# LSTM recurrence: where the two fp16 halves of the state are made, and the order of the products around them

## What was changed

VectorE writes the fp16 high half `hh` straight from the product of output gate and tanh of the cell, and then the same product once more in float32 into a new SBUF tile `hs`, where before it wrote the state in PSUM, scaled it into `hh` and formed the low half `hl`. GpSimd now forms `hl = hs - hh`, between its norms and splits, which are spread over the half-row steps of a tile. The state is no longer scaled by 64, nor is the input; the gates' descaling factor follows. The residual sum reads `hs`, and waits for it. TensorE does the forget gate's three input products of the next step between the high and the low state products, and the next step's input products wait for `hs` of an earlier step instead of its residual sum.

```diff
--- before.py
+++ after.py
@@ -1466,6 +1466,7 @@
         xn = n.sb("xn", [C, B, TILE])
         xh = n.sb("xh", [C, 2, B, TILE], F16)
         xl = n.sb("xl", [C, 2, B, TILE], F16)
+        hs = n.sb("hs", [C, 2, N])
         hh = n.sb("hh", [C, 2, N], F16)
         hl = n.sb("hl", [C, 2, N], F16)
         cg = n.sb("cell_gate", [C, 2, 2, N])
@@ -1488,7 +1489,7 @@
                 sp.dma_start(xin[:, k, :, :], x2_t[:, :, k * TILE:(k + 1) * TILE]).then_inc(x_in[k], 16)
                 sp.dma_start(xres[:, k, :, :], x2[:, k * SPAN:(k + 1) * SPAN]).then_inc(res_in[k], 16)
 
-        group_norm_coefficients(nc, n, stats2, coef, SA, first_loads)
+        group_norm_coefficients(nc, n, stats2, coef, 1.0, first_loads)
         with nc.Block() as block:
             @block.vector
             def _(dve):
@@ -1512,7 +1513,7 @@
         tc_ready = [n.sem(f"tc_ready{q}") for q in range(2)]
         h_done = [n.sem(f"h_done{q}") for q in range(2)]
         hh_done = [n.sem(f"hh_done{q}") for q in range(2)]
-        h_ready = [n.sem(f"h_ready{q}") for q in range(2)]
+        hl_done = [n.sem(f"hl_done{q}") for q in range(2)]
         x3_rows = n.sem("x3_rows")
         st_done = n.sem("st_done")
         stored = [n.sem(f"stored{k}") for k in range(2)]
@@ -1553,57 +1554,63 @@
 
             @block.tensor
             def _(pe):
-                def x_part(k, r, q):
+                def x_part(k, r, q, gates):
 
 
                     hi = xh[:, k, q * HALF:(q + 1) * HALF, r * W:(r + 1) * W]
                     lo = xl[:, k, q * HALF:(q + 1) * HALF, r * W:(r + 1) * W]
-                    for g in range(GATES):
+                    for g in gates:
                         w = GATE_W[g]
                         for p, (a, b) in enumerate(((wh, hi), (wh, lo), (wl, hi))):
                             nc.tensor.matmul(z[q][r % 2][:, g * N:(g + 1) * N], a[:, w, :], b,
                                              start=(g % 2 == 0 and p == 0), stop=False, skip_group_check=True)
 
-                def h_part(t, r, q, wait=True):
-
-                    def product(g, a, b):
-                        return nc.tensor.matmul(z[q][r % 2][:, g * N:(g + 1) * N], a[:, GATES + GATE_W[g], :], b[:, q, :],
-                                                start=False, stop=True, skip_group_check=True)
-
+                def h_product(r, q, g, a, b):
+                    return nc.tensor.matmul(z[q][r % 2][:, g * N:(g + 1) * N], a[:, GATES + GATE_W[g], :], b[:, q, :],
+                                            start=False, stop=True, skip_group_check=True)
+
+                def h_high(t, r, q, wait):
                     if wait:
                         pe.wait_ge(hh_done[q], t)
-                    for g in (FORGET, IN, CELL, OUT):
-                        product(g, wh, hh)
-                        product(g, wl, hh)
+                    for g in range(GATES):
+                        h_product(r, q, g, wh, hh)
+                        h_product(r, q, g, wl, hh)
+
+                def h_low(t, r, q, wait):
                     if wait:
-                        pe.wait_ge(h_ready[q], t)
-                    product(FORGET, wh, hl)
-                    product(IN, wh, hl).then_inc(z_first[q], 1)
-                    product(CELL, wh, hl)
-                    last = product(OUT, wh, hl)
-                    last.then_inc(z_second[q], 1)
+                        pe.wait_ge(hl_done[q], t)
+                    h_product(r, q, FORGET, wh, hl)
+                    h_product(r, q, IN, wh, hl).then_inc(z_first[q], 1)
+                    h_product(r, q, CELL, wh, hl)
+                    h_product(r, q, OUT, wh, hl).then_inc(z_second[q], 1)
 
                 def tile(i, k, first=False, last=False):
                     for r in range(ROWS):
                         t = i * (2 * ROWS) + (k * ROWS + r)
                         for q in range(2):
-                            h_part(t, r, q, not (first and r == 0))
-
+                            wait = not (first and r == 0)
+                            h_high(t, r, q, wait)
+                            ahead = None
                             if q == 0:
                                 if not (first and r < 2):
-                                    pe.wait_ge(x3_rows, t * 2 - 2)
-                                x_part(k, r, 1)
+                                    pe.wait_ge(h_done[1], t - 1)
+                                ahead = (k, r, 1)
                             elif r < ROWS - 1:
                                 if not (first and r == 0):
-                                    pe.wait_ge(x3_rows, t * 2 - 1)
-                                x_part(k, r + 1, 0)
+                                    pe.wait_ge(h_done[0], t)
+                                ahead = (k, r + 1, 0)
                             elif not last:
-                                pe.wait_ge(x3_rows, t * 2 - 1)
+                                pe.wait_ge(h_done[0], t)
                                 pe.wait_ge(xl_done, i * (2 * B) + (k + 2) * B)
-                                x_part(1 - k, 0, 0)
+                                ahead = (1 - k, 0, 0)
+                            if ahead is not None:
+                                x_part(*ahead, (FORGET,))
+                            h_low(t, r, q, wait)
+                            if ahead is not None:
+                                x_part(*ahead, (IN, CELL, OUT))
 
                 pe.wait_ge(xl_done, B)
-                x_part(0, 0, 0)
+                x_part(0, 0, 0, range(GATES))
                 tile(0, 0, first=True)
                 tile(0, 1)
                 with pe.Fori(1, NT // 2 - 1) as i:
@@ -1616,7 +1623,7 @@
             def _(act):
                 def gate_fn(out, q, s, g, fn):
                     return nc.scalar.activation(out, z[q][s][:, g * N:(g + 1) * N], fn,
-                                                bias=bc[:, GATE_W[g]:GATE_W[g] + 1], scale=DESCALE)
+                                                bias=bc[:, GATE_W[g]:GATE_W[g] + 1], scale=1.0 / SW)
 
                 def in_place(q, s, g):
                     return z[q][s][:, g * N:(g + 1) * N]
@@ -1671,9 +1678,6 @@
                     nc.vector.tensor_tensor(cg[:, q, 0, :], prod[:, q, 0, :], prod[:, q, 1, :],
                                             ALU.add).then_inc(c_ready[q], 1)
 
-                def state(q, s):
-                    return z[q][s][:, OUT * N:(OUT + 1) * N]
-
                 def residual(i, k, r, q, reused):
 
                     if r == 0 and q == 0:
@@ -1681,7 +1685,7 @@
                             dve.wait_ge(stored[k], i * 16)
                         dve.wait_ge(res_in[k], i * 16 + 16)
                     cols = slice(q * N, (q + 1) * N)
-                    nc.vector.tensor_tensor(xout[:, k, r, cols], state(q, r % 2), xres[:, k, r, cols],
+                    nc.vector.tensor_tensor(xout[:, k, r, cols], hs[:, q, :], xres[:, k, r, cols],
                                             ALU.add).then_inc(x3_rows, 1)
 
                 def between(i, k, r, q, first):
@@ -1696,19 +1700,16 @@
                         for q in range(2):
                             dve.wait_ge(tc_ready[q], t + 1)
                             dve.wait_ge(g_out[q], t + 1)
-                            nc.vector.tensor_tensor(state(q, s), state(q, s), tc[:, q, :],
+                            nc.vector.tensor_tensor(hh[:, q, :], z[q][s][:, OUT * N:(OUT + 1) * N], tc[:, q, :],
+                                                    ALU.mult).then_inc(hh_done[q], 1)
+                            nc.vector.tensor_tensor(hs[:, q, :], z[q][s][:, OUT * N:(OUT + 1) * N], tc[:, q, :],
                                                     ALU.mult).then_inc(h_done[q], 1)
-                            dve.wait_ge(h_done[q], t + 1)
-                            nc.vector.tensor_scalar(hh[:, q, :], state(q, s), SA, None,
-                                                    ALU.mult).then_inc(hh_done[q], 1)
-                            dve.wait_ge(hh_done[q], t + 1)
-                            nc.vector.scalar_tensor_tensor(hl[:, q, :], state(q, s), SA, hh[:, q, :],
-                                                           ALU.mult, ALU.subtract).then_inc(h_ready[q], 1)
 
                             goes_on = not (last and r == ROWS - 1 and q == 1)
                             if goes_on:
                                 products(t + q, (r + q) % 2, 1 - q)
                                 new_cell(t + q, 1 - q)
+                            dve.wait_ge(h_done[q], t + 1)
                             residual(i, k, r, q, reused)
                             if goes_on and r + q < ROWS:
                                 between(i, k, r + q, 1 - q, first)
@@ -1739,22 +1740,40 @@
                     nc.gpsimd.tensor_tensor(xl[:, k, b, :], xn[:, b, :], xh[:, k, b, :],
                                             ALU.subtract).then_inc(xl_done, 1)
 
-                def tile(i, k, started):
-
```

(48 more changed lines are left out.)

## What the kernel has to compute

```python
def step(carry, xw_t):              # xw = x @ Wx + bias, for all rows
    h, c = carry
    z = xw_t + h @ Wm
    zi, zf, zo, zg = jnp.split(z, 4, axis=-1)
    i = jax.nn.sigmoid(zi)
    f = jax.nn.sigmoid(zf)
    o = jax.nn.sigmoid(zo)
    g = jnp.tanh(zg)
    c_new = f * c + i * g
    h_new = o * jnp.tanh(c_new)
    return ((h_new, c_new), h_new)
...
x = x + _L2_conv_ref(_gn(x), L2_conv_Wix, L2_conv_Wim, ...)
```

## Where the time went without the edit

| what | value |
|---|---|
| time, median of 3 runs | 2898.95 us (2893.39 to 2904.58) |
| the profiled execution: time, span | 2904.02 us, 2902.3 us |
| LSTM stage, first input matmul to last residual sum | 1380.8 to 2207.3 us |
| 1400 to 2200 us (800 us): busy PE, DVE, ACT, POOL | 696.56, 755.21, 549.97, 238.47 us |
| granted TensorE clock, 1400 to 2200 us | 1.00 |
| there, longest waits: POOL lstm_xl for ACT lstm_xh | 494.2 us |
| ACT lstm_tanh_c for DVE lstm_cell_gate | 251.2 us |
| PEld and PE lstm_z (state products) for DVE lstm_hh | 172.7 and 94.1 us |

### One profiled run, no edit

How to read it: one execution, slowest core, us unless ns; L and a number is a source line. 1 busy time by engine, 2 the same in 40 slices (tenths; PEclk the granted TensorE clock), 3 DMA queues, 4 the chain that set the end, 5 groups by cost and what they waited for, 6 DMA issues and landing times. The chain is left out here.

```text
span 2902.3 us, 54834 instructions
## 1 busy us (share of the span) xinstructions
PE 2289.7 (79%) x18324; PEld 1595.6 (55%) x18324; DVE 2192.7 (76%) x4132; ACT 1715.9 (59%) x3213; POOL 1188.0 (41%) x1148
## 2 busy tenths in 40 slices
PE   4888877677736766763988888888885999999998
PEld 2444333232324444441776777766774777777776
DVE  7888878566624778876899999999997666666666
ACT  4887877555657766752676666666663333333333
POOL 5586774000033423335422333233321555555555
PEclk9999999799968889885999999999998999999999
DMA  8787744899933756647232233332333323222221
GB/s 296 224 252 217 221 133 123 307 375 357 354 105 103 258 185 220 232 147 247 102 131 106 111 130 130 130 109 110 128 116 114 108 94 108 94 105 98 101 102 51
DMA packets 286230, 481.28 MB, mean 166 GB/s; under 512 B 16434, under 2 KB 150082, under 8 KB 273858
## 3 DMA queue, kind: packets, MB, share of 16 engines
q1 hardware_dynamic: 152626, 412.72, 40.3%
q10 hardware_dynamic: 133520, 67.51, 8.0%
HBM read 292.34 MB, written 168.95 MB: 159 GB/s over the span
## 5 line engine op out<-in xcount | busy, mean ns | idle before, releaser
L1739 POOL TENSOR_TENSOR lstm_xl<-lstm_xn,lstm_xh 128x512 f16<-128x512 f32 x128 | 154.0, 1204 | 503.3 <-ACT lstm_xh L1628 503.3
L1618 ACT ACTIVATE lstm_z<-lstm_z,lstm_bias 128x256 f32<-128x256 f32 x768 | 320.1, 441 | 8.4 <-PE lstm_z L1570 8.4
L1570 PE MATMUL lstm_z<-lstm_hh,lstm_wh 128*128 128x256 f16 x1024 | 240.8, 276 | 104.0 <-DVE lstm_hh L1702 94.5
L569 PE MATMUL dw_gate<-dw_xe,dw_v 128*64 128x512 f16 x768 | 211.0, 413 | 107.0 <-DVE dw_xo L742 49.6
L1564 PE MATMUL lstm_z<-lstm_xh,lstm_wh 128*128 128x256 f16 x1024 | 279.7, 273 | 13.7 <-POOL lstm_xl L1739 13.7
L1564 PE MATMUL lstm_z<-lstm_xl,lstm_wh 128*128 128x256 f16 x1024 | 279.7, 273 | 0.0
L1564 PE MATMUL lstm_z<-lstm_xh,lstm_wl 128*128 128x256 f16 x1024 | 279.7, 273 | 0.0
L1073 POOL TENSOR_TENSOR tri_xl<-tri_xn,tri_xh 128x512 f32 x128 | 156.7, 1224 | 273.8 <-ACT tri_xn L1215 273.7
L1644 ACT ACTIVATE lstm_tanh_c<-lstm_cell_gate 128x256 f32<-128x256 f32 x256 | 106.7, 417 | 255.0 <-DVE lstm_cell_gate L1671 254.8
L1570 PE MATMUL lstm_z<-lstm_hh,lstm_wl 128*128 128x256 f16 x1024 | 238.2, 273 | 0.0
L569 PE MATMUL dw_gate<-dw_xo,dw_v 128*64 128x512 f16 x768 | 211.3, 414 | 0.0
(11 more groups left out here) (293 smaller groups left out, 7818.0 us busy)
## 6 DMA issues: line engine op xcount, KB each, us to landing
dw_xq<-in_x_quads_dram SPq DMA_DIRECT2D x32, 1152.0 KB, 7.6
hf<-dw_bt ACTq DMA_DIRECT2D x64, 512.0 KB, 3.9
mix_hin<-hf SPq DMA_DIRECT2D x64, 512.0 KB, 6.0
mix_xin<-in_x_mix_dram SPq DMA_DIRECT2D x64, 512.0 KB, 7.1
tri_xin<-x SPq DMA_DIRECT2D x64, 512.0 KB, 3.4
tri_xr<-x SPq DMA_DIRECT2D x64, 512.0 KB, 4.2
x<-tri_xo SPq DMA_DIRECT2D x64, 512.0 KB, 3.2
lstm_xin<-x SPq DMA_DIRECT2D x32, 1024.0 KB, 8.8
```

The costliest lines, as they stand in the source:

```text
L569: last = nc.tensor.matmul(ps[u][half, :], v[:, s, wt, u, dc, kern, :], tile[:, s, hl, u, :, :, dc:dc + SK].rearrange("p b r k -> p (b r) k ...
L1570: return nc.tensor.matmul(z[q][r % 2][:, g * N:(g + 1) * N], a[:, GATES + GATE_W[g], :], b[:, q, :], start=False, stop=True, skip_group_ch ...
L1618: return nc.scalar.activation(out, z[q][s][:, g * N:(g + 1) * N], fn, bias=bc[:, GATE_W[g]:GATE_W[g] + 1], scale=DESCALE)
L1739: nc.gpsimd.tensor_tensor(xl[:, k, b, :], xn[:, b, :], xh[:, k, b, :], ALU.subtract).then_inc(xl_done, 1)
```

## A guess before measuring

TensorE was to bound LSTM steps without statistics (2.75 us), VectorE those with them (3.0): 2.87 us on average instead of 3.21, over 256 steps 87 us saved, 2899 - 87 = 2812 us, range 2780 to 2855.

## Measured

The edit cost 6.9% of the run time.

The changed kernel takes 3100.66 us (3095.12 to 3105.15) against 2901.76 us before, over 4 runs each: ratio 1.0689, interval 1.0666 to 1.0712. It is 199 us slower where 87 us of gain were forecast. The profiled execution spans 3098.3 us.

The account below looks back on a forecast made before the run.

Parts of the forecast that it names:

- 87 us of gain: LSTM stage, 256 half-row steps: each falls from 3.21 to 2.87 us, taking the kernel from 2899 to 2812 us.
- 2.62 us of matmuls a step: TensorE in the LSTM stage: 24 matmuls a step at 0.109 us each.
- small waits: TensorE in steps without statistics: added to 2.62 us of matmuls, they make a step of, say, 2.75 us.
- steps with statistics: LSTM half-row steps in rows with statistics: VectorE stays the limit, at about 3.0 us a step, from 3.54.
- collisions of the sum of the cell: VectorE's cell sum, usually 0.42 us, took 1.31 once while GpSimd was normalising; already in the 3.54, may hit more often.
- steps without statistics: LSTM half-row steps in rows without statistics: TensorE becomes the limit, at about 2.75 us a step, from 2.88.
- VectorE's removed operation and the earlier high half: LSTM state: low half (0.42 us) goes to GpSimd, high half comes about 0.46 us earlier; VectorE's work falls about 0.46 a step.
- the way to a slower kernel that the forecast named: GpSimd's low half comes late behind norms and splits, adding 0.6 us to each step: about 2966 us; slower given 0.04.
- 2.87 us a step: LSTM stage: average of 2.75 us without and 3.0 us with statistics, against 3.21 before.
- the forecast's own sum: VectorE's work in a step with statistics: 3.54 us falls by about 0.46 to 3.08.

## Review

### Why the prediction was wrong

**The main cause: the input's last split came too late, once a tile.** A split is the subtraction on GpSimd that makes the fp16 low half of the next tile's input; a tile has four rows, so eight half-row steps and four splits, and TensorE needs all four before the next tile's first input products. The forecast gave TensorE 2.62 us of matmuls a step "and small waits", and had no term for a wait for a split. That is the step that failed: the wait was 4.85 us, once a tile, at the tile's edge. Before, GpSimd did the splits in a tile's first four half-row steps, each right behind the high half of the input that ScalarE makes in that step. These lines of the timeline of the kernel before show the last split of a tile ended at 1807.37 us, before the steps with statistics, the norms of the tile after next already following, and the next tile's first split at 1822.07.

```profile
1800.37 1.22 POOL L1739 TENSOR_TENSOR lstm_xl<-lstm_xn,lstm_xh 128x512 f16<-128x512 f32 x1 [2.97 <-ACT lstm_xh L1628]
...
1800.49 0.41 DVE L1684 TENSOR_TENSOR lstm_xout<-lstm_z,lstm_xres 128x256 f32<-128x256 f32 x1
...
1806.15 1.22 POOL L1739 TENSOR_TENSOR lstm_xl<-lstm_xn,lstm_xh 128x512 f16<-128x512 f32 x1 [1.67 <-ACT lstm_xh L1628]
...
1808.63 3.19 POOL L1732 TENSOR_SCALAR lstm_xn<-lstm_xin,lstm_coef 128x512 f32<-128x512 f32 x4 [1.26 <-DMA lstm_xin<-x]
...
1822.07 1.16 POOL L1739 TENSOR_TENSOR lstm_xl<-lstm_xn,lstm_xh 128x512 f16<-128x512 f32 x1 [10.26 <-ACT lstm_xh L1628]
```

The change moved the splits to the fourth to seventh half-row step of the tile, each behind a low half of the state in GpSimd's order of work, the last one behind the low half of the tile's last step but one. That low half needs the state, which needs gates and VectorE; so TensorE, which should run the other half's products meanwhile, stood for 4.85 us, and the two halves no longer overlapped. One step took 7.24 us where its neighbours took 3.65, and matmuls after the standstill ran 0.21 us apart instead of 0.109, at a granted clock of 0.50. With the input's low half of each tile's first row taken from zeros, so that nothing waited there, the kernel took 2929.39 us instead of 3100.66: 171 us, of which about 155 are shorter steps and 12 an earlier start of the stage. With the splits two steps earlier and the rest unchanged it took 2853.71 us, against 2901.27 before; so what costs is not that low halves stand in GpSimd's queue, but how late the splits stand in it. With the splits left late, but TensorE's wait put behind the state products again, it still took 3084.47 us.

**The second cause: the collisions were mis-sized.** The forecast counted only collisions of the sum of the cell, as they were in the kernel before; that they might come more often it said without a price. It put the longest one, 1.31 us at 1822.19, down to GpSimd's normalising. But the norms had ended at 1811.82; the line of 1822.07 above shows that it was a split. And it overlooked that the residual sum's first operand moved from PSUM to SBUF. In the lines above the old residual sum takes 0.41 us beside a split; the new one took 1.37, in three steps of eight, and with the edge's wait gone in four. Reading that operand from PSUM again, with the number and place of VectorE's and GpSimd's operations the same and the edge's wait away in both kernels, took the time from 2929.39 to 2823.84 us: 105 us, 0.41 us a step. The sum of the cell itself changed little on average, 575 ns before and 613 in the changed kernel, but its collisions with norms now lie in the steps without statistics, at 0.78 us instead of 0.42; that was read from the traces, not tested alone.

**What held.** Without the edge's wait and the residual's collisions the kernel took 2823.84 us, 77 us below the kernel before, where 87 were forecast (with a part of the input's low half and of the stored value left out, at equal numbers of operations; some 7 us of the 77 are that its first state came at 1381.8 and not at 1388.6 us, as no split was waited for). VectorE's removed operation and the earlier high half are worth about what was forecast where VectorE sets the step: three of the four steps with statistics took 3.24 us before, less 0.46 is 2.78, and with both causes removed they took 2.72. The low half on GpSimd is covered by the eight high and three input products: in the changed kernel TensorE waited for it once, 0.4 us. So the way to a slower kernel that the forecast named, a low half late by 0.6 us in each step, did not happen, though its ingredients, GpSimd's order and the splits, were the right ones: the forecast asked what the splits would do to the low half, and not what the low half would do to the splits.

**What was mis-assigned.** That the kernel with both causes removed came so near to the forecast, 2.91 us a step for 2.87, is in part luck: the steps of one kind came out longer than forecast and those of the other shorter. Steps without statistics were to be TensorE's, at 2.75 us. Three of four took 3.08, in the changed kernel and in the one with both causes removed alike, and that is 0.2 us longer than before. The trace shows a chain there through VectorE and ScalarE: the cell's sum, its tanh, the other half's gates, the product, the next sum, with 0.78 us for the sum instead of 0.42; that this chain sets the step is read from the trace, not tested. Steps with statistics were to be VectorE's, at 3.0, although the forecast's own sum gave 3.08; without the residual's collisions three of four took 2.72. That sum began from 3.54 us for such a step, worked out as if all other steps took 2.88: in the trace of the kernel before one of those four takes about 3.8, the one with the 1.31 us sum, and the steps with statistics 3.34 on average.

Of the 199 us, 171 are the split's and 105 the residual sum's, against 77 gained by the idea. The three are differences between neighbours in one row of kernels, so they are bound to add up; in another order the shares could differ.

### What to carry to other kernels

An operation that is put in an engine's queue makes everything behind it in that queue wait for its inputs too; ask of each operation there who needs it, and by when, and not only whether the engine has idle time (GpSimd was busy 238 of 800 us here). Here it was enough to move four operations a tile forward by two half-row steps: 3100.66 to 2853.71 us. And when an operand moves from PSUM to SBUF, count the inputs that VectorE reads from SBUF and look at what GpSimd does at that moment.

### What the runs showed of the hardware

A VectorE sum with two SBUF inputs stands while a GpSimd operation on SBUF that began first runs: 1.37 us beside a split of 1.34 (started 0.25 us after it) and 0.78 beside a norm of 0.78, against 0.41 to 0.42 alone. With one input in PSUM it takes 0.41 us beside a split of 1.37. Where VectorE's sum came first, GpSimd was held up: with the splits two steps earlier, a norm started 0.18 us after a sum of the cell took 1.20 us instead of 0.78. The Trainium skill has this rule in "SBUF — State Buffer", section "Who interferes with whom": VectorE instructions with two SBUF inputs contend with GpSimd instructions that read SBUF. Those with at most one, outside the two-port modes, do not. The order of issue decides who blocks; that the other blocks in full is said there of the two-port modes. The traces agree: 1.37 us, 0.41 us, and a residual sum that began behind a split and ended 0.28 us after it, at 1793.28.

TensorE's granted clock was 0.50, the lower of the two levels, for the 3.40 us behind the standstill of 4.85 us, and 1.00 again from 1804 us on; in the kernel whose splits stayed late, but were waited for behind the state products, it was 0.50 for 4.20 us behind a standstill of 4.25. In the kernel without the edge's wait it was 1.00 over 1400 to 2200 us.
